# Last stage of a graph layer shared with ScalarE, early indices loaded on their own, adds written as scalar_tensor_tensor

## The diff under test

A new input `src_first` holds the 51 index columns of the early gathers (128 x 51); it is loaded first on SyncE's queue, and the whole `idx` moves to ScalarE's queue behind `dst`. The two subtractions of the table split, the bias add of A and the first add of the last stage become `scalar_tensor_tensor` with a factor of 1 or -1. In the last stage, mean and variance of the last tile of each group of four are computed on ScalarE (Identity and Square with accumulation), VectorE's small operations are put between other pairs, and ScalarE normalises a group one group later.

```diff
-            sp.dma_start(idx[:], src).then_inc(s_idx, 16)
+            sp.dma_start(idx_first[:], src_first).then_inc(s_first, 16)
...
-            pool.wait_ge(s_idx, 16)
-            for k, e in EARLY_OF.items():
+            pool.wait_ge(s_first, 16)
+            for e in range(EARLY):
                 pool.indirect_dma_start(
                     out=early[:, e, :], out_offset=None, in_=x,
-                    in_offset=bass.IndirectOffsetOnAxis(ap=idx[:, k:k + 1], axis=0)
+                    in_offset=bass.IndirectOffsetOnAxis(ap=idx_first[:, e:e + 1], axis=0)
                 ).then_inc(s_xrows, 16)
+            pool.wait_ge(s_idx, 16)
...
             act.dma_start(dwin, dst).then_inc(s_dst, 16)
+            act.dma_start(idx[:], src).then_inc(s_idx, 16)
...
-            for j, (_, n, slot) in enumerate(TAIL):
-                these = slice(slot, slot + n)
-                act.wait_ge(s_var, j + 1)
-                nc.scalar.activation(sd[:, these], meanvar[:, these, 1], ACT.Sqrt,
-                                     bias=eps[:, 0:1]).then_inc(s_sd, 1)
+
+            def normalise(j):
+                _, n, slot = TAIL[j]
                 act.wait_ge(s_scale, j + 1)
                 for i in range(slot, slot + n):
                     nc.scalar.activation(hist[:, i, :], hist[:, i, :], ACT.Identity, scale=rstd[:, i:i + 1],
                                          bias=shift[:, i:i + 1]).then_inc(s_norm, 1)
+
+            for j, (_, n, slot) in enumerate(TAIL):
+                these = slice(slot, slot + n)
+                if j in ON_ACT:
+                    i, at = ON_ACT[j], BY_ACT[j]
+                    act.wait_ge(s_z, j + 1)
+                    nc.scalar.activation(fix[:], hist[:, i, :], ACT.Identity, scale=1.0 / D,
+                                         accum_out=meanvar[:, i, 0:1]).then_inc(s_mean, 1)
+                    act.wait_ge(s_mean, at)
+                    nc.scalar.activation(fix[:], hist[:, i, :], ACT.Square, bias=meanvar[:, i, 0:1], scale=-1.0,
+                                         accum_out=squares[:, i:i + 1]).then_inc(s_squares, 1)
+                    act.wait_ge(s_squares, at)
+                    nc.scalar.activation(meanvar[:, i, 1:2], squares[:, i:i + 1], ACT.Identity,
+                                         scale=1.0 / D).then_inc(s_actvar, 1)
+                    act.wait_ge(s_actvar, at)
+                act.wait_ge(s_var, j + 1)
+                nc.scalar.activation(sd[:, these], meanvar[:, these, 1], ACT.Sqrt,
+                                     bias=eps[:, 0:1]).then_inc(s_sd, 1)
+                if j:
+                    normalise(j - 1)
+            normalise(len(TAIL) - 1)
...
-                    nc.vector.tensor_tensor(split[:, 2, 2 * i:2 * i + n, :], rest[:, i % 2, 0:n],
-                                            split[:, 1, 2 * i:2 * i + n, :], ALU.subtract).then_inc(s_split3, 1)
+                    nc.vector.scalar_tensor_tensor(split[:, 2, 2 * i:2 * i + n, :], split[:, 1, 2 * i:2 * i + n, :],
+                                                   -1.0, rest[:, i % 2, 0:n], ALU.mult, ALU.add).then_inc(s_split3, 1)
...
-                    nc.vector.tensor_tensor(rest[:, i % 2, 0:n], b_pair[:, i % 2, 0:n],
-                                            split[:, 0, 2 * i:2 * i + n, :], ALU.subtract).then_inc(s_rest, 1)
+                    nc.vector.scalar_tensor_tensor(rest[:, i % 2, 0:n], split[:, 0, 2 * i:2 * i + n, :], -1.0,
+                                                   b_pair[:, i % 2, 0:n], ALU.mult, ALU.add).then_inc(s_rest, 1)
...
-                    nc.vector.tensor_tensor(a_sb[:, t, :], ps_a[t % 2][:, 0, :], bias[:], ALU.add).then_inc(s_aev, 1)
+                    nc.vector.scalar_tensor_tensor(a_sb[:, t, :], ps_a[t % 2][:, 0, :], 1.0, bias[:], ALU.mult,
+                                                   ALU.add).then_inc(s_aev, 1)
...
-                nc.vector.tensor_tensor(y, y, rows[:, slot:slot + n, :], ALU.add).then_inc(s_taken, 1)
+                nc.vector.scalar_tensor_tensor(y, rows[:, slot:slot + n, :], 1.0, y, ALU.mult,
+                                               ALU.add).then_inc(s_taken, 1)
+                dve.wait_ge(s_taken, j + 1)
+                guarded = step(nc.vector.scalar_tensor_tensor(y, y, FLT_MAX, y, ALU.is_le, ALU.mult))
                 if j:
-                    deviations(j - 1)
-                dve.wait_ge(s_taken, j + 1)
-
-                step(nc.vector.scalar_tensor_tensor(y, y, FLT_MAX, y, ALU.is_le, ALU.mult))
-                if j:
-                    scales(j - 1)
+                    inverted = deviations(j - 1)
...
-                dve.wait_ge(s_o, done[0])
-                step(nc.vector.scalar_tensor_tensor(z, y, 0.0, x_sb[:, t:t + n, :], ALU.max, ALU.add))
-                dve.wait_ge(s_o, done[0])
-                for i in range(slot, slot + n):
-                    step(nc.vector.bn_stats(stats[:, i, :], hist[:, i, :]))
-                dve.wait_ge(s_o, done[0])
-                for i in range(slot, slot + n):
+                dve.wait_ge(s_o, guarded)
+                nc.vector.scalar_tensor_tensor(z, y, 0.0, x_sb[:, t:t + n, :], ALU.max, ALU.add).then_inc(s_z, 1)
+                if j:
+                    scales(j - 1, inverted)
+                dve.wait_ge(s_z, j + 1)
+                here = slot + n - (j in ON_ACT)
+                for i in range(slot, here):
+                    counted = step(nc.vector.bn_stats(stats[:, i, :], hist[:, i, :]))
+                dve.wait_ge(s_o, counted)
+                for i in range(slot, here):
                     last = nc.vector.bn_aggr(meanvar[:, i, :], stats[:, i, :])
```

More of the change, by code:

```diff
@@ L21 @@
 EARLY = 51
+EARLY_GROUPS = [8 + 2 * e for e in range(EARLY)]
 SPLITS = 3
@@ L25, with build @@
 PRODUCT_SPANS = ((27, 61, 6), (61, 95, 6), (95, 123, 6), (123, 151, 6), (151, 179, 6), (179, 205, 6), (205, 231, 5))
-def build(nc, x, xt, src, src_t, dst, theta_t, phi_t, theta_b, phi_b, out):
+def build(nc, x, xt, src_first, src, src_t, dst, theta_t, phi_t, theta_b, phi_b, out):
     N, D = x.shape
@@ L45, in build @@
     NG = len(START)
-    EARLY_GROUPS = [8 + 2 * e for e in range(EARLY)]
     EARLY_OF = {START[g]: e for e, g in enumerate(EARLY_GROUPS)}
@@ L109, in build @@
     NORMALISED = [sum(n for _, n, _ in TAIL[:j + 1]) for j in range(len(TAIL))]
+    ON_ACT = {j: slot + n - 1 for j, (_, n, slot) in enumerate(TAIL) if n == 4}
+    BY_ACT = [sum(i <= j for i in ON_ACT) for j in range(len(TAIL))]
     with ExitStack() as ctx:
@@ L150, in build @@
         idx = sb("idx", [P, STEPS], I32)
+        idx_first = sb("idx_first", [P, EARLY], I32)
         reset = sb("reset", [P, STEPS])
@@ L192, in build @@
         shift = sb("shift", [P, SLOTS])
+        squares = sb("squares", [P, SLOTS])
         hist_flat = hist[:].rearrange("p u d -> p (u d)")
@@ L214, in build @@
         s_xt = [[sem(f"xt_chunk_loaded{h}_{part}") for part in range(2)] for h in range(2)]
+        s_first = sem("first_src_loaded")
         s_idx = sem("src_loaded")
@@ L272, in build @@
         s_o = sem("output_steps")
+        s_z = sem("tiles_summed")
+        s_mean = sem("tile_means")
+        s_squares = sem("tile_squares")
+        s_actvar = sem("tile_variances")
         s_var = sem("variances_ready")
@@ L814, in step @@
                 ins.then_inc(s_o, 1)
-            def scales(j):
-                _, n, slot = TAIL[j]
-                these = slice(slot, slot + n)
-                dve.wait_ge(s_o, done[0])
-                nc.vector.scalar_tensor_tensor(shift[:, these], meanvar[:, these, 0], -1.0, rstd[:, these],
-                                               ALU.mult, ALU.mult).then_inc(s_scale, 1)
+                return done[0]
             def deviations(j):
@@ L826, in deviations, with scales @@
                 dve.wait_ge(s_sd, j + 1)
-                step(nc.vector.reciprocal(rstd[:, slot:slot + n], sd[:, slot:slot + n]))
+                return step(nc.vector.reciprocal(rstd[:, slot:slot + n], sd[:, slot:slot + n]))
+            def scales(j, inverted):
+                _, n, slot = TAIL[j]
+                these = slice(slot, slot + n)
+                dve.wait_ge(s_o, inverted)
+                if j in ON_ACT:
+                    dve.wait_ge(s_mean, BY_ACT[j])
+                nc.vector.scalar_tensor_tensor(shift[:, these], meanvar[:, these, 0], -1.0, rstd[:, these],
+                                               ALU.mult, ALU.mult).then_inc(s_scale, 1)
             dve.wait_ge(s_x, 16 * (len(X_AT) + 1))
@@ L847, in _ @@
                             dve.wait_ge(s_out[i], 16)
-                dve.wait_ge(s_o, done[0])
-                step(nc.vector.scalar_tensor_tensor(z, y, 0.0, x_sb[:, t:t + n, :], ALU.max, ALU.add))
-                dve.wait_ge(s_o, done[0])
-                for i in range(slot, slot + n):
-                    step(nc.vector.bn_stats(stats[:, i, :], hist[:, i, :]))
-                dve.wait_ge(s_o, done[0])
-                for i in range(slot, slot + n):
```

(12 more changed lines are left out.)

## What the kernel has to compute

```python
# x: 6250 x 256 float32; src, dst: 100000 edges, sorted by dst
theta_x = (x[dst] - x[src]) @ theta_w.T + theta_b
phi_x = x[src] @ phi_w.T + phi_b
e = relu(theta_x + phi_x)
out = segment_max(e, dst, num_segments=6250)
out = where(isfinite(out), out, 0.0)
h = x + out
return (h - mean(h)) / sqrt(var(h) + 1e-5)     # over the 256 columns
```

## The kernel as it stood

| what | value |
|---|---|
| time, median of 3 runs | 1057.68 us (1057.27 to 1057.81) |
| the profiled execution: its own time / its span | 1059.1 us / 1057.2 us |
| POOL (GpSimd) busy | 787.2 us, 74% |
| DVE (VectorE) busy | 646.7 us, 61% |
| ACT (ScalarE) busy | 313.2 us, 30% |
| L397 gathers, x703: mean; idle before them | 970 ns; 214.2 us, almost all in pieces of 0.30 us |
| L385 gathers, x51: mean | 971 ns |
| L397 gathers over 1.0 us long that start between 84 and 175 us | 21, together 6.3 us above 0.95 us each |
| L736 and L744, TENSOR_TENSOR 128x512, between 60 and 140 us: mean | 691 and 686 ns |
| L791, TENSOR_TENSOR 128x256 with PSUM, x49: mean | 416 ns |
| DMA engines' busy share, 160 to 200 us | 0.84 |
| last stage, ScalarE for a group of four: Sqrt / normalising | 0.30 / 2.07 us |
| the ACT_TABLE_LOAD before the first Sqrt | 1.28 us |
| index array `idx`: size, issue to landing | 391 KB, 4.6 us |

### One profiled run, no edit

How to read it: one execution, slowest core, us unless ns; L and a number is a source line. 1 busy time by engine, 2 the same in 40 slices (tenths; PEclk the granted TensorE clock), 3 DMA queues, 4 the chain that set the end, 5 groups by cost and what they waited for, 6 DMA issues and landing times. The chain is left out here.

```text
span 1057.2 us, 11054 instructions
## 1 busy us (share of the span) xinstructions
PE 705.7 (67%) x3014; PEld 374.4 (35%) x3067; DVE 646.7 (61%) x1585; ACT 313.2 (30%) x653; POOL 787.2 (74%) x812
## 2 busy tenths in 40 slices
PE   5923345999799979885887687668849866663000
PEld 4821223444455444432333233323313324442000
DVE  5006777665666657664655555555655555667898
ACT  2314565433433342223222221222121111110244
POOL 6777777777777777777777777777777777775773
PEclk9965555999899998998999699979979997986555
DMA  8967888777777777777777777777776678885465
GB/s 248 382 222 244 266 269 275 253 228 232 227 244 227 246 232 241 222 252 228 227 231 249 227 233 245 234 228 232 233 224 222 211 229 296 292 277 173 140 190 156
DMA packets 120631, 250.67 MB, mean 237 GB/s; under 512 B 19205, under 2 KB 61146, under 8 KB 120570
## 3 DMA queue, kind: packets, MB, share of 16 engines
q1 hardware_dynamic: 81498, 143.77, 38.0%
q0 software_dynamic: 38640, 105.53, 35.4%
q10 hardware_dynamic: 432, 0.66, 0.3%
HBM read 134.47 MB, written 115.45 MB: 236 GB/s over the span
## 5 line engine op out<-in xcount | busy, mean ns | idle before, releaser
L397 POOL DMA_INDIRECT rows<-b_table,idx x703 | 682.2, 970 | 214.2 <-issue 186.4
L571 PE MATMUL ps_a<-work,shared 128*128 128x512 bf16 x2008 | 475.2, 389 | 75.2 <-DVE work L753 71.7
L571 PEld LDWEIGHTS ps_a<-work,shared 128*128 128x128 bf16 x2058 | 198.1, 100 | 325.2 <-issue 63.0
L468 ACT COPY hist<-acc 128x512 f32<-128x512 f32 x253 | 148.2, 586 | 548.0 <-DVE hist L720 547.9
L720 DVE SCALAR_TENSOR_TENSOR acc<-hist,reset,rows 128x256 f32<-128x256 f32 x173 | 85.4, 494 | 251.8 <-issue 144.1
L720 DVE SCALAR_TENSOR_TENSOR acc<-acc,reset,rows 128x256 f32<-128x256 f32 x253 | 124.7, 493 | 31.0 <-DMA rows<-b_table,idx 19.1
L720 DVE SCALAR_TENSOR_TENSOR hist<-acc,reset,rows 128x256 f32<-128x256 f32 x253 | 122.3, 483 | 26.6 <-DVE acc L720 0.9
L547 PE MATMUL ps_b<-diff_sb,conv_t 128*128 128x256 f32 x204 | 69.8, 476 | 68.4 <-ACT conv_t L460 68.4
L753 DVE TENSOR_SCALAR work<-short_sources,node 128x512 bf16<-128x512 int16 x343 | 114.4, 373 | 0.3 <-PE ps_a L571 0.2
L595 PE MATMUL ps_a<-theta_sb,shared 128*128 128x256 f32 x196 | 57.0, 447 | 37.6 <-DVE shared L791 29.8
L547 PEld LDWEIGHTS ps_b<-diff_sb,conv_t 128*128 128x128 f32 x204 | 45.4, 234 | 83.1 <-ACT conv_t L460 73.9
(11 more groups left out here) (133 smaller groups left out, 490.1 us busy)
## 6 DMA issues: line engine op xcount, KB each, us to landing
runmax<-hist SPq DMA_DIRECT2D x260, 384.0 KB, 3.1
rows<-b_table,idx POOLq DMA_INDIRECT x703, 3.5
b_table<-rows SPq DMA_DIRECT2D x7, 896.0 KB, 9.1
shared<-in_xt SPq DMA_DIRECT2D x49, 128.0 KB, 4.2
work<-b_table SPq DMA_DIRECT2D x24, 256.0 KB, 3.9
early<-in_x SPq DMA_DIRECT2D x12, 512.0 KB
out<-hist SPq DMA_DIRECT2D x11, 512.0 KB, 3.0
shared<-in_xt SPq DMA_DIRECT2D x7, 512.0 KB, 9.0
```

The costliest lines, as they stand in the source:

```text
L397: pool.indirect_dma_start(out=rows[:, PLACE[k], :], out_offset=None, in_=b_table, in_offset=bass.IndirectOffsetOnAxis(ap=idx[:, k:k + 1], ...
L468: nc.scalar.copy(hist[:, slot:slot + n - 1, :], acc[:, at:at + n - 1, :]).then_inc(s_copied, 1)
L571: mm = pe.matmul(ps_a[k][:].rearrange("p j d -> p (j d)"), split[:, part, t, k * P:(k + 1) * P], hot[:, i % HOT, :], start=(t == 0 and par ...
```

## Expected

The prediction took GpSimd's queue of indirect gathers to bound the kernel from the first index to the end. Its terms, 2.3 + 6.0 + 1.0 + 4.0 = 13.3 us, gave 1044.4 us, range 1041 to 1049.

## Measured

The edit hardly moved the run time (-0.38%).

The changed kernel took 1053.82 us (median of 8 executions, 1051.62 to 1055.68) against 1057.65 us before (8 executions, 1056.81 to 1058.20): a ratio of 0.9962, 95% interval 0.9951 to 0.9973. It is 3.8 us faster, where 13.3 us had been forecast.

A forecast was written before the change was run, and what follows sets the result against it.

The forecast's parts named there:

- the largest of its four terms: Table split: 21 long gathers beside TENSOR_TENSOR carry 6.3 us of surplus; 6.0 us expected back.
- the form of the instruction: Split and bias adds: gathers lengthen beside TENSOR_TENSOR, stay near 0.95 us beside SCALAR_TENSOR_TENSOR; 6.0 and 1.0 us back.
- the bias adds: Bias adds: gathers no longer held, 1.0 us expected back.
- The early start: Start of GpSimd's queue: the small index array lands about 2.3 us sooner, passed on to the end; gain 2.3 us.
- The last stage: Last stage: VectorE's group of four tiles shortens over eleven groups, 4.3 us less 0.3 at the end; net 4.0 us.
- The steady group: Last stage: VectorE's group of four tiles goes from 5.56 us to 5.17 us.
- the step that the queue of gathers keeps pace: Last stage: without its hold, GpSimd's queue keeps up with VectorE, 4 gathers in about 5.1 us.
- The table loads that were feared: Last stage: Square and Sqrt need different tables, ScalarE loads one (1.28 us) twice or more a group; plus 10 us.
- strongest way to a slower kernel: Last stage: ScalarE's table loads bound it at about 6.5 us a group, no split gain: 1060 us; slower 0.03.

## Looking back

### Why the prediction was wrong

The direction was right; the range, 1041 to 1049 us, did not hold the 1053.82 us, because the largest of its four terms rested on a wrong cause.

**The main cause of the 3.8 us is the last stage.** With the last stage alone rebuilt, the kernel took 1054.03 us against 1057.40, ratio 0.9967 (0.9956 to 0.9979), which is 3.4 us between the medians and all of the gain within its interval. One of four bn_stats and one of four bn_aggr left VectorE, and a group of four tiles took 5.16 us instead of 5.56 where VectorE did not wait for rows. The trace of that run shows 2.2 us less in the stage itself and 2.1 us less in the main loop, whose code had not been touched; how much of the 3.4 us the loop gave is not settled.

**The step that failed: the form of the instruction.** The forecast took it that long gathers lie beside TENSOR_TENSOR and that beside SCALAR_TENSOR_TENSOR they keep near 0.95 us, so that 6.0 us come back in the split and 1.0 in the bias adds. They do not. With only the four instructions rewritten as scalar_tensor_tensor, the kernel took 1056.34 us against 1057.40 (95% interval of the ratio 0.9984 to 1.0003), and a gather in the split took 1035 ns in the mean against 1033. What holds an indirect gather on GpSimd in the split is a VectorE instruction with two inputs in SBUF, in either form. In the kernel before, 84 gathers started well inside one of the two subtractions, the first add of the last stage or the running maximum with two SBUF inputs (at least 0.10 us after its start and 0.15 us before its end); every one was held, that is, it took over 0.96 us, and ended 0.81 to 0.83 us after the instruction's end. None of 77 was held that started inside the SCALAR_TENSOR_TENSOR of the running maximum when that read one input from PSUM. With the two subtractions reading one input from PSUM, same form and length, the changed kernel's gathers in the split fell from 1028 to 954 ns, and their time above 0.946 us each from 6.2 to 0.6 us. It ran about 4.5 us faster (ratio to the kernel before 0.9920 instead of 0.9962, from 4 executions on another chip). So the size of the term was near what the held gathers had to give, but not by a change of form. That kernel leaves out the right second and third parts of the split table. Of two kernels that have them right, the one in which ScalarE copies the input into PSUM was no faster (1058.80 us against 1057.40), and the one that moves an input of the second subtraction alone gained 2.0 us by its ratio (1057.90 us against 1060.21), with 5.9 us of such time left. The bias adds read one input from PSUM already and had nothing to give: 38 gathers started in them in the two traces, and none took more than 0.95 us.

The Trainium skill, "SBUF — State Buffer", section "Who interferes with whom", has this rule: "A DVE instruction with two SBUF inputs contends with a GpSimd instruction that reads SBUF". The traces agree (84 of 84 held against 0 of 77 in the kernel before); the indices of these gathers lie in SBUF.

The evidence was in the trace before the change. The instruction beside which gathers were short was the fold into or out of `acc`, which is PSUM; the same line reading `hist`, in SBUF, held 54 of 54. Comparing two forms of instruction, the forecast compared two places of an input.

**The early start was over-sized: 2.3 us forecast, 1.4 us in the trace.** The small index array still took 3.2 us from issue to landing, against 4.6 for the whole one, and the first gather began at 4.18 us instead of 5.57. Alone, with nothing else changed, the early load measured 1056.56 us against 1057.40, a gain of 0 to 1.9 us. That the queue has slack to pass it on was right: the first table gather came 1.7 us earlier and no new wait stood before it.

**The last stage was nearly right: 4.0 us forecast, 2.8 us in the trace, 3.4 us between the medians with the stage alone rebuilt.** The steady group was forecast at 5.17 us and took 5.16. What failed here is the step that the queue of gathers keeps pace. It keeps only just ahead: in three early groups the last gather took 3.2, 3.8 and 4.2 us to land instead of 2.8, in one of them another gather was also held for 0.59 us beside the add, and these groups took 5.62, 6.16 and 5.41 us. VectorE's waits for rows grew from 9.4 to 11.2 us. The forecast had counted on the add no longer holding gathers, and it still does. Why these landings were slow is not shown.

**The table loads that were feared did not come.** The forecast's strongest way to a slower kernel was that Square needs another table than Sqrt and ScalarE loads one twice or more a group. Identity, Square and Sqrt ran in the last stage after a single table load of 1.28 us, before the first Sqrt, as before.

The sum of the parts alone (1.1 + 0.8 + 3.4 = 5.3 us by medians) is above the 3.8 us of the whole; their intervals allow both.

### What to carry to other kernels

Where GpSimd's gathers set the pace, look at where the inputs of every two-input VectorE instruction lie that runs beside them: an input moved to PSUM frees the gathers, a rewrite from tensor_tensor to scalar_tensor_tensor with the same operands does not. An instruction with one input in SBUF is not safe for that alone, as the tensor_scalar below shows. Test a supposed cause against all instructions of the trace that share it and all that lack it before giving it 7 us; one line that runs with both kinds of operands is a ready-made experiment. And when a fix frees one engine, look at what it makes another wait for: with one copy more and single buffers, freed gathers waited for slots instead and the kernel was no faster (ratio 1.0009, 0.9999 to 1.0018).

### What the runs showed of the hardware that was not expected

- A held gather does not wait for VectorE to fall idle. It goes on when the one instruction in which it started ends, even if the next follows at once with two SBUF inputs again: 24 gathers in the two traces met such a pair, and all ended 0.81 to 0.83 us after the first of the two. A gather that starts at the very beginning of such an instruction is mostly spared: of 56 that started in its first 0.1 us 8 were held, and none of those that started in its first 0.04 us.
- Two SBUF inputs are not the only thing that holds a gather. The TENSOR_SCALAR that makes the one-hot matrices (L753, in the changed kernel L784) reads one SBUF tile, int16 to bf16, and does 128x512 in 0.34 us in the median, half the 0.68 us of the subtractions. Every gather that started well inside it was held (21 of 21 in either trace), again to 0.81 or 0.82 us after its end. The time of gathers above 0.946 us each that the loop keeps after the split is 9.5 us between 180 and 880 us before and 7.6 after. In the kernel before 3.3 us of it lies in gathers that started in this TENSOR_SCALAR and 5.4 in gathers that started in folds from `hist`. The Trainium skill, "SBUF — State Buffer", section "Who interferes with whom", names `tensor_scalar` among the operations that can contend with GpSimd in a faster mode that uses both ports, when their operands meet its conditions. The 42 held gathers agree; no run here changed this instruction.
- Holds lock in step. In the last stage of the kernel before, ten of the eleven groups of four held one gather for 0.46 us in their add, at the same place in the group each time; in the later groups of the changed kernel it is 0.07 us. When an input of the second subtraction alone was moved to PSUM, that one held none, and the first held 15 instead of 10. The gathers' time above 0.946 us each in the same loop also differs between executions (17.7 and 15.6 us in two traces of the same loop code); that this makes the spread of the kernel before (1055.51 to 1059.93 us in 28 executions on one chip) fits, but was not tested.
- The time of an execution exceeds the span of its trace by 1.88 to 1.98 us in 28 executions of the kernel before, but by 2.35 to 2.58 us in all 8 of the changed kernel and 2.31 to 2.49 us in all 7 with the last stage alone rebuilt; in the changed kernel with PSUM inputs, on another chip, it was 1.89 to 1.97 us again, so that half a microsecond of the about 4.5 us between these two lies outside the span. What the half microsecond is was not found. With the last stage alone rebuilt the median span was 3.8 us shorter than before (1051.7 against 1055.5 us), where the median time was 3.4 us shorter.
